# Routing, table and weight-split work cut into pieces and spread over the tiles of a fused graph-ODE and mixture-of-experts kernel

### Which function is being tuned?

```python
def _L0_gnn_ref(x, adj_mx, alpha_train, w, d, fc_in_w, fc_in_b, vt):
    h = jnp.einsum('bnd,ed->bne', x, fc_in_w) + fc_in_b
    alph = jax.nn.sigmoid(alpha_train)[:, None]
    w_eff = w * jnp.clip(d, 0.0, 1.0) @ w.T
    for _ in range(8):  # a scan in the original
        ax = jnp.einsum('nm,bmd->bnd', adj_mx, h)
        h = h + 1/8 * (alph * 0.5 * (ax - h) + h @ w_eff - h + x)
    return h

def _L0_ffn_ref(x, router_w, w1, w2, w3):
    probs = jax.nn.softmax(flat @ router_w.T, axis=-1)      # 8192 rows, 8 experts
    topk_probs, topk_idx = jax.lax.top_k(probs, 2)
    topk_probs = topk_probs / (jnp.sum(topk_probs, axis=-1, keepdims=True) + 1e-09)
    gates = jnp.einsum('nk,nke->ne', topk_probs, onehot(topk_idx))
    h = silu(einsum('nc,ehc->neh', flat, w1)) * einsum('nc,ehc->neh', flat, w3)
    y = einsum('neh,ech->nec', h, w2)
    return einsum('ne,nec->nc', gates, y)

x = x + _L0_gnn_ref(_layernorm(x), adj, ...)       # x is (16, 512, 128)
x = x + _L0_ffn_ref(_layernorm(x), router_w, w1, w2, w3)   # hidden size 341
```

### Which lines change?

The work of the first and second expert choice, of placing rows and of building the tile tables is cut into smaller functions and given to later and more tiles (up to t = 33 instead of 15), for which the tiles up to 39 are written out instead of looped. The split of w3 and w2 into high and low halves is cut into four parts between the z evacuations. Within a group all first-choice rows are moved ahead of all second-choice rows; the last group's moves start at tile 14 and come every second tile (before: from tile 11, every third). At the start, two loads move behind the adjacency's, the adjacency is scaled and rounded by row chunks, and the subtraction of one matrix's diagonal goes from VectorE to GpSimd. Other functions are split where the lines below call their parts.

```diff
 WIDE = 2 * UNROLL
+LOOP = 5 * UNROLL
 FIRST_SUM = 68
...
+        def table_bank(part):
+            return psR[0:1, TAB:512] if part == 0 else ps[0:1, 3, :]
         S = {}
...
             end = OLD // UNROLL * UNROLL
-            with eng.Fori(WIDE, end, UNROLL) as t0:
+            for t in range(WIDE, LOOP):
+                between(t)
+                step(t, t % UNROLL)
+            with eng.Fori(LOOP, end, UNROLL) as t0:
                 for u in range(UNROLL):
...
             sp.dma_start(dcol[:, 0:1], d).then_inc(s("in_w"), 16)
-            sp.dma_start(fcw, fc_w).then_inc(s("in_w"), 16)
-            sp.dma_start(bcol[:], fc_b).then_inc(s("in_w"), 16)
             sp.dma_start(alf, alpha.to_broadcast([P, N])).then_inc(s("in_a"), 16)
             sp.dma_start(adjT, adj_t.rearrange("(k p) n -> p k n", p=P)).then_inc(s("in_a"), 16)
+            sp.dma_start(fcw, fc_w).then_inc(s("in_b"), 16)
+            sp.dma_start(bcol[:], fc_b).then_inc(s("in_b"), 16)
             sp.dma_start(adjN, adj.rearrange("(k p) n -> p k n", p=P)).then_inc(s("in_n"), 16)
...
             pool.wait_ge(s("mhalf"), 1)
+            pool.wait_ge(s("in_w"), 48)
+            pool.wait_ge(s("in_n"), 32)
+            for k in range(NC):
+                blk = adjN[:, k, k * P:(k + 1) * P]
+                ins = nc.gpsimd.tensor_tensor(blk, blk, ident32, ALU.subtract)
+            ins.then_inc(s("n_full"), 1)
...
-            moves = [(q, k, half) for q in range(NP) for k in range(2) for half in range(2)]
+            moves = [(q, k, half) for k in range(2) for q in range(NP) for half in range(2)]
...
-            first_move = 11
+            first_move = 14
             for t in range(NTILES):
+                if t == 2:
+                    ln2_rstd(NG - 1, 1)
                 if t == 0:
...
                     group_moves(NG - 2, t + 1, t + 2)
-                if 1 <= t <= NP:
-                    ln2_rstd(NG - 1, t - 1)
+                if t == 1:
+                    ln2_rstd(NG - 1, 0)
                 if t == first_move:
                     route(NG - 1)
-                if t >= first_move and (t - first_move) % 3 == 0:
-                    n = (t - first_move) // 3
+                if t >= first_move and (t - first_move) % 2 == 0:
+                    n = (t - first_move) // 2
                     group_moves(NG - 1, n, n + 1)
...
-            act.wait_ge(s("a_full"), 1)
-            copy(B[:, 0, 0], adjT).then_inc(s("a_hi"), 1)
-            act.wait_ge(s("a_full"), 2)
+            for k in range(NC):
+                act.wait_ge(s("a_full"), k + 1)
+                copy(B[:, 0, 0, k], adjT[:, k]).then_inc(s("a_hi"), 1)
+            act.wait_ge(s("n_scale"), 1)
+            act.wait_ge(s("n_full"), 1)
             for k in range(NC):
...
-                if 2 <= t < 2 + NP:
-                    ln2_norm(NG - 1, t - 2)
-                    ln2_hi(NG - 1, t - 2)
-                if t == 5:
+                if 3 <= t < 3 + NP:
+                    ln2_norm(NG - 1, t - 3)
+                    ln2_hi(NG - 1, t - 3)
+                if t == 6:
                     rt_evac(NG - 1, 0)
                     rt_evac(NG - 1, 1)
-                if t == 7:
+                if t == 8:
                     expo(NG - 1)
...
             a = Steps(dve, s("a_steps"), 0, 1)
-            dve.wait_ge(s("sig"), 1)
+            dve.wait_ge(s("in_a"), 32)
             for k in range(NC):
...
             a.done(ins)
-            a.wait()
-            v.scalar_tensor_tensor(adjT, adjT, DT * 0.5 * p2(SA[1]), sig.unsqueeze(1).to_broadcast([P, NC, N]),
-                                   ALU.mult, ALU.mult).then_inc(s("a_full"), 1)
             dve.wait_ge(s("wp_done"), 4)
             v.tensor_copy(Wp[:, 5:9], ps[:, 4, 0:4 * D].rearrange("p (a d) -> p a d", a=4)).then_inc(s("wp"), 1)
+            dve.wait_ge(s("sig"), 1)
+            a.wait()
+            for k in range(NC):
+                v.scalar_tensor_tensor(adjT[:, k], adjT[:, k], DT * 0.5 * p2(SA[1]), sig, ALU.mult, ALU.mult).then_inc(s("a_full"), 1)
             dve.wait_ge(s("sig"), 2)
-            v.tensor_scalar(sigc[:], sigc[:], DT * 0.5 * p2(SA[1]), None, ALU.mult)
+            v.tensor_scalar(sigc[:], sigc[:], DT * 0.5 * p2(SA[1]), None, ALU.mult).then_inc(s("n_scale"), 1)
             for k in range(NC):
-                blk = adjN[:, k, k * P:(k + 1) * P]
-                ins = v.tensor_tensor(blk, blk, ident32, ALU.subtract)
-            ins.then_inc(s("a_full"), 1)
-            dve.wait_ge(s("a_hi"), 1)
-            v.tensor_tensor(B[:, 0, 1], adjT, B[:, 0, 0], ALU.subtract).then_inc(s("a_split"), 1)
-            dve.wait_ge(s("a_full"), 2)
-            dve.wait_ge(s("a_hi"), 2)
+                dve.wait_ge(s("a_hi"), k + 1)
+                ins = v.tensor_tensor(B[:, 0, 1, k], adjT[:, k], B[:, 0, 0, k], ALU.subtract)
+            ins.then_inc(s("a_split"), 1)
+            dve.wait_ge(s("n_scale"), 1)
+            dve.wait_ge(s("n_full"), 1)
+            dve.wait_ge(s("a_hi"), NC + 1)
             for k in range(NC):
...
-            def weights(k):
+            def weights(k, part, parts):
                 dve.wait_ge(s("f_hi"), k + 1)
+                n = E // parts
+                mine = slice(part * n, (part + 1) * n)
                 if k < 2:
...
                     t = (W1, W3)[k]
-                    ins = v.scalar_tensor_tensor(t[:, 1, :, 0:HID], src, p2(SW), t[:, 0, :, 0:HID], ALU.mult, ALU.subtract)
+                    ins = v.scalar_tensor_tensor(t[:, 1, mine, 0:HID], src[:, mine], p2(SW), t[:, 0, mine, 0:HID],
+                                                 ALU.mult, ALU.subtract)
                 else:
...
                         src = stage[0:n, c * E * D:(c + 1) * E * D].rearrange("p (e d) -> p e d", e=E)
-                        ins = v.scalar_tensor_tensor(W2[0:n, 1, :, c, :], src, p2(SW), W2[0:n, 0, :, c, :],
+                        ins = v.scalar_tensor_tensor(W2[0:n, 1, mine, c, :], src[:, mine], p2(SW), W2[0:n, 0, mine, c, :],
                                                      ALU.mult, ALU.subtract)
-                ins.then_inc(s("f_split"), 1)
+                if part == parts - 1:
+                    ins.then_inc(s("f_split"), 1)
...
                 if g > 1:
-                    second_choice(h - 1)
+                    second_mask(h - 1, second_choice(h - 1))
                 v_lo(b0, 0, 0)
...
                     gates(h - 1)
-                    place(h - 1)
+                    place_rows(h - 1, place(h - 1))
                 u_all(h)
...
                 bias_add(b0)
+                if g == NG - 1:
+                    table_first()
                 v_lo(b1, 1, 0)
+                if g == NG - 1:
+                    table_shares(0)
                 next_lo(b1 + 1)
...
                 ln2_lo(h, 1)
-                z_lo(b0, 0, (2, 3))
+                z_lo(b0, 0, (2,))
+                if g == NG - 1:
+                    table_places(0)
+                z_lo(b0, 0, (3,))
                 bias_add(b1)
                 next_stats(b1 + 2)
+                if g == NG - 1:
+                    table_copy(0)
+                for c in range(NC - 1):
+                    z_lo(b1, 1, (c,))
+                    if g < 3:
+                        weights(g, c, NC)
+                first_choice(h)
+                z_lo(b1, 1, (NC - 1,))
                 if g < 3:
-                    weights(g)
-                if g == NG - 1:
-                    table_first()
-                z_lo(b1, 1, (0, 1, 2))
-                first_choice(h)
-                z_lo(b1, 1, (3,))
+                    weights(g, NC - 1, NC)
...
                 table_counts(0, run3[:])
-                table_places(0)
-                table_copy(0)
...
                     x2_chunk(NG - 1, t - 1)
-                if 3 <= t < 3 + NP:
-                    ln2_lo(NG - 1, t - 3)
-                if t == 7:
+                if 4 <= t < 4 + NP:
+                    ln2_lo(NG - 1, t - 4)
+                if t == 8:
                     first_choice(NG - 1)
-                if t == 8:
-                    second_choice(NG - 1)
                 if t == 9:
+                    steps_of["second"] = second_choice(NG - 1)
+                if t == 10:
+                    second_mask(NG - 1, steps_of["second"])
+                if t == 11:
                     gates(NG - 1)
-                if t == 10:
+                if t == 12:
                     v.tensor_copy(prev[:], run[:]).then_inc(s("counted"), 1)
                     dve.wait_ge(s("counted"), 1)
-                    place(NG - 1)
-                if t == 11:
+                    steps_of["place"] = place(NG - 1)
+                if t == 13:
+                    place_rows(NG - 1, steps_of["place"])
+                if t == 14:
                     table_counts(1, prev[:])
-                if t == 12:
+                if t == 16:
+                    table_shares(1)
+                if t == 18:
                     table_places(1)
```

(66 more changed lines are left out.)

### What does the profiler show before the change?

How to read it: one execution, slowest core, us unless ns; L and a number is a source line. 1 busy time by engine, 2 the same in 40 slices (tenths; PEclk the granted TensorE clock), 3 DMA queues, 4 the chain that set the end, 5 groups by cost and what they waited for, 6 DMA issues and landing times.

```text
span 640.8 us, 15604 instructions
## 1 busy us (share of the span) xinstructions
PE 558.8 (87%) x5061; PEld 413.1 (64%) x5062; DVE 416.6 (65%) x1280; ACT 351.1 (55%) x762; POOL 317.3 (50%) x360
## 2 busy tenths in 40 slices
PE   3999998997999999999979978789999799999700
PEld 1545574664757566666747867678888688888600
DVE  4885457676867777776757758946566466666664
ACT  2335238465373646555344687647667476766620
POOL 2100012274474757476561777647777565655600
PEclk9999999898999999999989989989999899999855
DMA  6452000411010100111013433323444444335688
GB/s 204 131 186 88 2 1 1 154 37 32 19 41 32 36 28 32 33 36 36 32 40 62 82 74 88 78 57 91 96 97 128 97 94 92 89 87 151 237 262 262
DMA packets 88117, 54.85 MB, mean 86 GB/s; under 512 B 63925, under 2 KB 80821, under 8 KB 86634
## 3 DMA queue, kind: packets, MB, share of 16 engines
q1 hardware_dynamic: 79418, 35.79, 21.9%
q0 software_dynamic: 8640, 18.30, 8.8%
HBM read 22.27 MB, written 24.58 MB: 73 GB/s over the span
## 4 chain that ended last, share of the span: by engine, by line
PE 60%; DVE 15%; POOL 8%; ACT 5%; issue 5%; DMA 4%; SPq 2%; ACTq 0%; DVEq 0%; POOLq 0%
PE ps L1392 13%; PE ps L1393 13%; PE ps L1394 13%; PE ps L1642 7%; PE ps L1644 6%; PE ps L1643 6%; POOL slots L511 4%; POOL rstd L532 2%; DMA B<-ybuf 1%; ACT xn L649 1%; DVE stage L1331 1%; DVE gb L910 1%; DMA stage<-in_adj_t 1%; DVE B L1336 1%; POOL rstd L500 1%
## 5 line engine op out<-in xcount | busy, mean ns | idle before, releaser
L511 POOL DMA_INDIRECT slots<-pay,idx x128 | 130.9, 1023 | 92.5 <-DVE idx L1092 58.4
L567 POOL DMA_INDIRECT ybuf<-xu,B x142 | 136.5, 962 | 79.0 <-ACT xu L786 49.7
L1642 PE MATMUL ps<-B,W 128*128 128x256 f16 x426 | 118.0, 277 | 19.3 <-DVE stage L1331 10.2
L1644 PE MATMUL ps<-B,W 128*128 128x256 f16 x426 | 117.4, 276 | 0.0
L1643 PE MATMUL ps<-B,W 128*128 128x256 f16 x426 | 117.4, 275 | 0.0
L1349 DVE TENSOR_TENSOR B<-ps,B 128x768 f16<-128x768 f32 x55 | 52.7, 958 | 49.7 <-ACT B L590 46.2
L1392 PE MATMUL ps<-W,B 128*128 x426 | 78.9, 223 | 2.0 <-ACT xu L786 2.0
L1393 PE MATMUL ps<-W,B 128*128 x426 | 78.8, 224 | 0.0
L1394 PE MATMUL ps<-W,B 128*128 x426 | 78.7, 223 | 0.0
L1346 DVE SCALAR_TENSOR_TENSOR ps<-ps,stage 128x768 f32<-128x768 f32 x55 | 53.2, 967 | 30.4 <-ACT stage L772 30.2
L500 POOL TENSOR_TENSOR rstd<-var,mhalf 128x4 f32<-128x4 f32 x16 | 20.1, 1254 | 103.1 <-DVE var L825 102.9
(11 more groups left out here) (245 smaller groups left out, 1423.3 us busy)
## 6 DMA issues: line engine op xcount, KB each, us to landing
X<-in_x SPq DMA_DIRECT2D x8, 512.0 KB, 4.1
out_rows<-X SPq DMA_DIRECT2D x8, 512.0 KB, 4.9
stage<-in_w_t SPq DMA_DIRECT2D x2, 1364.0 KB
ybuf<-xu,B POOLq DMA_INDIRECT x142
slots<-pay,idx POOLq DMA_INDIRECT x128, 2.4
gb<-ybuf SPq DMA_DIRECT2D x2, 1024.0 KB, 5.3
ub<-ybuf SPq DMA_DIRECT2D x2, 1024.0 KB, 7.7
zb<-ybuf SPq DMA_DIRECT2D x2, 1024.0 KB, 9.0
```

Of the source, the lines that this page charges most:

```text
L511: nc.gpsimd.indirect_dma_start(out=slots, out_offset=bass.IndirectOffsetOnAxis(ap=places[:, k, tt:tt + 1], axis=0), in_=rows[:, tt, :], in ...
L567: nc.gpsimd.indirect_dma_start(out=ybuf, out_offset=bass.IndirectOffsetOnAxis(ap=XS[:, u, a, 0:1], axis=0), in_=Y[:, u % NY, a, :], in_off ...
L1642: mm(o, hi, XTf[:, u, 0], start=True, stop=False)
L1644: ins = mm(o, lo, XTf[:, u, 0], start=False, stop=True)
```

### What were the times without the change?

| | |
|---|---|
| median of 3 runs | 641.24 us (641.08 to 641.46) |
| profiled execution | 642.61 us, its span 640.8 us |
| TensorE matmul busy | 558.8 us (87%) |
| VectorE busy | 416.6 us (65%) |
| ScalarE busy | 351.1 us (55%) |
| GpSimd busy | 317.3 us (50%) |
| mean granted TensorE clock | 0.953 of full |
| chain that ended last | PE 60%, DVE 15%, POOL 8%, ACT 5%, issue 5%, DMA 4% |

### Faster or slower?

Faster: a run takes 2.3% less time than it did.

The changed kernel takes 627.08 us (median of 4, 625.25 to 627.61) beside 641.35 us for the kernel before on the same chip: ratio 0.977, 95% interval 0.974 to 0.979.

A forecast was written before the change was run, and what follows sets the result against it. TensorE was taken to bound the kernel up to its last tile. The terms 1.5 + 5.5 + 4.3 + 5 + 9.7 - 4 + 2.5 sum to 24.5 us gained, so 617 us; range 608 to 628 us.

The forecast's parts named there:

- Start: At the kernel's start, where weight powers wait 3.4 us behind the adjacency scaling: about 1.5 us back.
- Weight split: Ahead of the tiles, split weights give back 5.5 us of TensorE's 8.5 us behind the z evacuation.
- two half-clock stretches: Two long gaps closed at the weights return lost clock; with one at the table, some 5 us more.
- First table: Ahead of the tiles, TensorE's wait behind VectorE's building of this table goes: 4.3 us back.
- its clock: One long gap closed at the table ahead of the tiles; a gap's lost clock was put at 1.7 us.
- Narrow tiles and the last table: Hidden product's wait: 8 of 10.2 us, plus 1.7 us clock; fewer loop turns and earlier end of table wait: 2.5 us.
- GpSimd's backlog: Late puts and padding stores delay tile 40's load; TensorE's 3.9 us wait there grows by 4 us.
- seven intervals of 1.1 us: In wide tiles, GpSimd falls behind TensorE by 1.1 us per two tiles with one move, seven times.
- the risk: Wide tiles now carry VectorE's moved work; their own waits could then cost 5 to 8 us.

### Why was the prediction right in direction and range, and 10 us too hopeful?

The prediction put 617 us, a gain of 24.5 us; the measured time is 627.08 us against 641.35, inside the range of 608 to 628 us by 0.9 us. The main cause of the gain is that VectorE's routing and table work no longer comes in pieces ahead of a tile's hidden product: the profiled execution of the changed kernel is 10.0 us ahead at tile 0 and 22.5 us at tile 16. With the last two tables built in whole pieces at tiles 14 to 18, and all else as in the changed kernel, the time was 634.09 us: 7 us given back, of which 3.9 us are one TensorE wait for the table's rows. What the spread choice and placing work gave ahead of tile 14 was not undone by itself; that share rests on the waits. The main cause of the shortfall is that several closed gaps opened others: the weight split and the first table gave less than their waits promised, and the wait ahead of tile 40 took more. Below, each term of the forecast stands beside what the profiled executions show.

- **Start, predicted 1.5 us: 2.2 us, by another way.** The weight powers' wait fell from 3.4 to 0.8 us, but the first adjacency power started at 22.67 us against 22.85. Its chain now ran through GpSimd's four diagonal subtractions, 3.60 us. With these on VectorE (0.89 us) the power started at 20.94 us, every batch 1.7 us earlier, and the kernel took 623.73 us. Another 0.9 us came from TensorE's clock: the first power's matmuls of 512 columns, started 0.43 us apart, turned to 0.215 us apart at 25.5 us instead of 27.5. This part is luck: in the changed kernel with only the padding stores moved, and with only the last tables in whole pieces, which start alike (22.64 and 22.69 us), the turn came at 27.9 and 27.7 us and batch 1 was 1.3 and 1.1 us later than in the changed kernel. The rest came before 54 us, where a wait of 0.8 us for the low half of the first power is gone. The Trainium skill, "TensorE: Matmul & The Clock Gate", section "Wait — 56ns, not 53.3ns?", gives 426.7 and 215.7 ns between such matmuls at 1.2 and at 2.4 GHz. By that rule, the trace agrees that both kernels ran the first matmuls at 1.2 GHz, though the windows of the kernel before print a granted clock of 1.00 there.
- **Weight split, predicted 5.5 us and two half-clock stretches (3.4 us): 4.0 us.** This is the term that missed most. A half-clock stretch is a piece of the span in which the granted clock was half of full. The forecast was that cutting the split of w3 and w2 into four parts closes TensorE's wait behind the z evacuation. It fell by 3.9 us and both half-clock stretches went, but TensorE then waited 2.5 us for the mask of the choice work, where there was no such wait in these batches before nor with the split whole again. The prediction also took 5.5 us of a wait of which only 3.9 us were the split's: with the split whole again it was 8.5 us as before, batch 15 came 3.9 us later, and the kernel took 629.34 us. These two make 4.1 of the 4.9 us missed; the rest is open.
- **First table, predicted 4.3 us and its clock (1.7 us): 3.8 us.** Its wait fell from 4.3 to 0.4 us, but TensorE then waited 2.1 us for tile 0's load, and the clock was still granted at half for 3.4 us (6.8 us before).
- **Narrow tiles and the last table, predicted 9.7 and 2.5 us, together 12.2: 12.5 us.** From tile 0 to 16 the lead grew by 12.5 us. That the total fits is in part luck: the wait for the hidden product fell by 5.2 us (10.2 to 5.0), not by the 8 us that were forecast, while two half-clock stretches of 3.4 us went and not one; the wait for the last table went from 2.8 us to none, as forecast. Between tiles 16 and 34 the wide tiles then lost 1.9 us, with 2.0 us of short waits behind VectorE, which now does the table's pieces there; of that the forecast named only the risk. The order of the moves has no part that these runs resolve: with the former order the time was 627.86 us, less than 1 us from the changed kernel's.
- **GpSimd's backlog, predicted 4 us: the wait grew by 4.1 us, the loss was 5.7.** The mechanism was right: a put or scatter every 1.26 us, six of them in two tiles (7.6 us), against 6.5 us of TensorE, made tile 31's puts (the writes of its rows to `ybuf`) late; SyncE's padding stores, 5.2 us late against the tiles, and then tile 40's load followed. The forecast's own seven intervals of 1.1 us come to 7.7 us, and it gives no reason for taking 4 of them, so that the 4 us fit the wait owes something to luck. With the last group's moves every third tile the wait fell from 8.0 to 3.4 us and the kernel took 621.13 us. Left out were a further wait of 0.9 us for an earlier tile's load, and the clock, granted at half for 10.2 us instead of 3.4; as most of the 10.2 us were idle, matmuls ran at half clock for 4.3 us, which costs only some 0.4 us more than before.
- **Padding.** Moved on SyncE's queue behind the loads of tiles 40 to 47, the stores took tile 40's wait away and brought 7.5 us of waiting at tile 48, where their landing (2.65 us) held the load as well: 626.93 us. So the wait is backlog and stores in series on the loading queue. Of the two things tried, only the shorter backlog made it smaller; another place or queue for the stores is open.

Put together from the profiled executions: 2.2 + 4.0 + 3.8 + 12.5 - 1.9 - 5.7 = 14.9 us, beside 15.0 us between the spans. Of the 24.5 us, 4.9 were missed at the weights, 2.2 at the first table, 1.9 in the wide tiles and 1.7 at tile 40, against 0.7 more at the start and 0.3 more in the narrow tiles; the terms are rounded.

### What carries over to other kernels?

Cut long pieces of a helper engine's work where the bounding engine waits for them, but price each closed gap by what waits next: here TensorE's wait for the weight split's engine fell by 3.9 us and two half-clock stretches went, and 4.0 us came out. When the bounding engine is made faster, add up every queue that must keep pace over the same tiles: eight moves (two scatters each) at every second tile cost 6 us against every third, and fixed stores in an in-order load queue turn a late put into a wait many tiles later. An operation handed to a free engine is only free off the chain: with four subtractions back on VectorE every batch started 1.7 us earlier than with them on GpSimd, and the median was 3.4 us lower.

### What did the hardware show that was not expected?

- A subtraction of two 128x128 float32 blocks took 0.918 us on GpSimd (median of four) and four took 0.89 us on VectorE, about 4 times as long on GpSimd. The Trainium skill, "GPSIMD Engine Reference", section "3.1 Elementwise — side-by-side cycle accounting", gives 1.96 times for a float32 add of N = 2048. At 128 elements a partition the measured ratio is twice that; no run here has the larger size.
- A wait of about 2 us on TensorE is followed by a half-clock stretch in some kernels and not in others: behind tile 0's wait the changed kernel had one of 3.4 us (2.1 us waited), with the weight split whole there was none (1.9 us waited), nor with the padding stores moved (2.4 us waited). It shifts a total by 1.7 us (half of 3.4), which is as much as some of the terms that were summed.
- The first power's matmuls reached full speed at 25.5 us in the changed kernel and at 27.9 and 27.7 us in two kernels with the same start, as told above. In the changed kernel the granted clock was 0.50 from 20 to 24 us; in the other two the windows print 1.00 there, while the matmuls started 0.43 us apart all the same.
